# Adding DMAs for the difference and the last sum of each quantized weight unit

### Which function is being tuned?

```python
w = w_fp32.astype(jnp.bfloat16)
w_g = w.reshape(-1, g)                                   # g = 64
scale = jnp.clip(jnp.mean(jnp.abs(w_g), axis=-1, keepdims=True), 1e-08, None)
q = jnp.clip(jnp.round(w_g / scale), -1, 1)
w_hat = (q * scale).reshape(w.shape)
return w + jax.lax.stop_gradient(w_hat - w)
...
x = x + xattn(layernorm(x), ctx, mask, Wq, Wk, Wv, Wo)
gate, up = split(layernorm(x) @ quant(w_gate_up).T)
x = x + rms_norm(silu(gate) * up) @ quant(w_proj).T
```

### What does the change do?

For units 0 to 21 the difference and the last sum leave VectorE. ScalarE writes the negated weight into a new ring `qn`, behind its copy of the scales. GpSimd then issues a DMA that adds the signed value `qd` to it (`deduct`), and a second one that adds the result to the weight (`add`). The sum of unit u - 1 is issued after the difference of unit u. Units 22 and 23 keep both steps on VectorE, and GpSimd makes no sums itself any more. Readers of the weights wait for the landing of the second DMA, and a slot of `qn` is written again only after the sum of the unit six before has landed.

```diff
-POOL_UNITS = 4
+DVE_TAIL = 2
...
+        qn = sb("qn", [P, RING, UNIT], BF16)
...
             def add(u):
-                pool.wait_ge(less_done, u + 1)
-                nc.gpsimd.tensor_tensor(w_ffn[:, u, :], w_ffn[:, u, :], qd[:, u % RING, :], ALU.add
-                                        ).then_inc(w_early, 1)
+                pool.wait_ge(d_acc[u % RING], 16 * (u // RING + 1))
+                pool.dma_start(w_ffn[:, u, :], qn[:, u % RING, :], accum_op=ALU.add).then_inc(w_acc[u % RING], 16)
+
+            def deduct(u):
+                pool.wait_ge(minus_done, u + 1)
+                pool.wait_ge(signed_done, u + 1)
+                pool.dma_start(qn[:, u % RING, :], qd[:, u % RING, :], accum_op=ALU.add).then_inc(d_acc[u % RING], 16)
+
+            def updates(first, end):
+                for u in range(first, min(end, NU - DVE_TAIL)):
+                    deduct(u)
+                    if u:
+                        add(u - 1)
+                if end >= NU - DVE_TAIL:
+                    add(NU - DVE_TAIL - 1)
...
+            updates(0, DVE_AT["rows"] - 1)
             for b in range(B):
                 pool.wait_ge(q_rd[b], 48)
                 pool.wait_ge(k_rd[b], 48)
                 fetch(2 * EARLY + b)
-                pool.wait_ge(max_done, 1)
-                for u in range(b * POOL_UNITS // B, (b + 1) * POOL_UNITS // B):
-                    add(u)
             for b in range(B):
                 pool.wait_ge(m_rd[b], 32)
                 fetch(2 * EARLY + B + b)
             for i in range(2 * EARLY + 2 * B, NU // 2):
                 fetch(i)
+            updates(DVE_AT["rows"] - 1, DVE_AT["o1"] - 1)
             rstd_of(2)
+            updates(DVE_AT["o1"] - 1, DVE_AT["x1"] - 1)
             rstd_of(3)
+            updates(DVE_AT["x1"] - 1, NU)
...
                     A(qs[:, u % RING, :], ps_scale, ACT.Copy).then_inc(scale_done, 1)
+                    if u < NU - DVE_TAIL:
+                        if u >= RING:
+                            act.wait_ge(w_acc[u % RING], 16 * (u // RING))
+                        A(qn[:, u % RING, :], w_ffn[:, u, :], ACT.Copy, scale=-1.0).then_inc(minus_done, 1)
                     if u > 2 * EARLY:
                         size_to(u + 1 + LOOK)
...
             def less(u):
-                if 0 <= u < NU:
+                if NU - DVE_TAIL <= u < NU:
...
             def ready(u):
-                if POOL_UNITS <= u < NU:
-                    dve.wait_ge(less_done, u + 1)
+                if NU - DVE_TAIL <= u < NU:
+                    dve.wait_ge(less_done, u - NU + DVE_TAIL + 1)
...
             def added(u):
-                if u < POOL_UNITS:
-                    dve.wait_ge(w_early, u + 1)
-                else:
-                    dve.wait_ge(w_ready, u - POOL_UNITS + 1)
+                dve.wait_ge(d_acc[u % RING], 16 * (u // RING + 1))
...
             def weights(u):
-                if u < POOL_UNITS:
-                    pe.wait_ge(w_early, u + 1)
+                if u < NU - DVE_TAIL:
+                    pe.wait_ge(w_acc[u % RING], 16 * (u // RING + 1))
                 else:
-                    pe.wait_ge(w_ready, u - POOL_UNITS + 1)
+                    pe.wait_ge(w_ready, u - NU + DVE_TAIL + 1)
```

More of the change, by code:

```diff
@@ L180, in xattn_ffn @@
             "abs_done sum_ps scale_done guard_done above_done")
-        kept_done, signed_done, less_done, w_early, w_ready = many(
-            "kept_done signed_done less_done w_early w_ready")
+        kept_done, signed_done, less_done, minus_done, w_ready = many(
+            "kept_done signed_done less_done minus_done w_ready")
         gu_ps, sil_done, h_done, sq_done, rms_ps, msq_done, rinv_done = many(
@@ L190, in xattn_ffn @@
         raw_ld = [sem(f"raw_ld{i}") for i in range(NU // 2)]
+        d_acc, w_acc = ([sem(f"{n}{r}") for r in range(RING)] for n in ("d_acc", "w_acc"))
         block = ctx.enter_context(nc.Block())
```

### Where does the old version spend its time?

How to read it: one execution, slowest core, us unless ns; L and a number is a source line. 1 busy time by engine, 2 the same in 40 slices (tenths; PEclk the granted TensorE clock), 3 DMA queues, 4 the chain that set the end, 5 groups by cost and what they waited for, 6 DMA issues and landing times.

```text
span 155.5 us, 2159 instructions; the slowest of 8 cores (149.1 to 155.5 us)
## 1 busy us (share of the span) xinstructions
PE 114.0 (73%) x786; PEld 71.3 (46%) x786; DVE 122.2 (79%) x223; ACT 79.3 (51%) x122; POOL 23.6 (15%) x31
## 2 busy tenths in 40 slices
PE   0003939996834376797789899359998999999970
PEld 0002629976312032212223333138998789788630
DVE  0513658966982997999999699779999998978961
ACT  3005617548707225866665614579987874533000
POOL 3450000000753910360000002200000000000130
PEclk9999999999985559569978999857999999999998
DMA  4999999857797808059993000000000000000003
GB/s 106 130 71 268 275 234 246 193 161 171 130 184 244 135 2 135 2 93 164 150 205 69 4 0 0 0 0 0 0 4 2 4 0 0 0 4 0 0 0 105
DMA packets 7559, 13.57 MB, mean 87 GB/s; under 512 B 933, under 2 KB 3300, under 8 KB 7294
## 3 DMA queue, kind: packets, MB, share of 16 engines
q0 software_dynamic: 3264, 6.29, 26.0%
q1 hardware_dynamic: 4286, 7.16, 17.3%
HBM read 18.49 MB, written 1.19 MB: 127 GB/s over the span
## 4 chain that ended last, share of the span: by engine, by line
PE 38%; DVE 26%; DMA 19%; SPq 6%; ACT 5%; issue 4%; POOL 1%; ACTq 0%
PE ps L692 12%; DMA wq_s<-in_wq 12%; PE ps L786 7%; PE ps L893 6%; DMA kst<-k_dram 5%; PE ps L685 3%; DVE qd L458 3%; DVE qd L450 3%; PE ps L774 3%; DVE mx L575 3%; ACT big L367 3%; DVE qd L485 3%; DMA k_dram<-kstage 2%; DVE qd L489 2%; SPq L227 2%
## 5 line engine op out<-in xcount | busy, mean ns | idle before, releaser
L333 ACT ACTIVATE qa<-w_ffn 128x1024 bf16<-128x1024 bf16 x24 | 25.1, 1053 | 21.1 <-DMA w_ffn<-in_w_all 21.1
L342 ACT ACTIVATE qs<-ps 128x1024 bf16<-128x1024 f32 x24 | 24.5, 1022 | 12.1 <-PE ps L685 11.7
L685 PE MATMUL ps<-qa,block 128*128 128x512 bf16 x48 | 17.2, 446 | 17.1 <-ACT qa L333 14.3
L692 PE MATMUL ps<-ctx_s,w_ffn 128*128 128x200 f16 x256 | 24.8, 256 | 0.4 <-DVE big L640 0.4
L692 PEld LDWEIGHTS ps<-ctx_s,w_ffn 128*128 128x128 bf16 x256 | 23.0, 101 | 2.9 <-issue 0.7
L753 PE MATMUL ps<-kst,qst 101*100 101x361 f16 x32 | 9.5, 398 | 10.5 <-DVE mx L575 4.8
L575 DVE TENSOR_REDUCE mx<-ps 100x2 f32<-100x722 f32 x16 | 13.5, 901 | 4.5 <-PE ps L753 4.4
L485 DVE TENSOR_TENSOR qd<-qa,qs 128x1024 bf16<-128x1024 bf16 x24 | 16.4, 683 | 0.0
L489 DVE TENSOR_TENSOR qd<-qd,qs 128x1024 bf16<-128x1024 bf16 x24 | 16.4, 682 | 0.0
L450 DVE SCALAR_TENSOR_TENSOR qd<-w_ffn,qd 128x512 uint32<-128x512 uint32 x24 | 16.4, 682 | 0.0
L458 DVE TENSOR_TENSOR qd<-qd,w_ffn 128x1024 bf16<-128x1024 bf16 x24 | 16.4, 682 | 0.0
(11 more groups left out here) (66 smaller groups left out, 147.8 us busy)
## 6 DMA issues: line engine op xcount, KB each, us to landing
w_ffn<-in_w_all POOLq DMA_DIRECT2D x12, 512.0 KB, 12.0
ctx_s<-in_ctxT SPq DMA_DIRECT2D x2, 722.0 KB, 12.7
wq_s<-in_wq SPq DMA_DIRECT2D x1, 1024.0 KB, 18.1
wo_s<-in_wo SPq DMA_DIRECT2D x1, 1024.0 KB, 8.8
qst<-q_dram SPq DMA_DIRECT2D x6, 100.0 KB, 3.5
kst<-k_dram SPq DMA_DIRECT2D x6, 90.2 KB, 4.8
xs<-in_x SPq DMA_DIRECT2D x2, 200.0 KB
q_dram<-qstage SPq DMA_DIRECT2D x2, 200.0 KB, 3.0
```

What stands on the lines that cost most here:

```text
L333: A(qa[:, u % RING, :], w_ffn[:, u, :], ACT.Abs, scale=2.0).then_inc(abs_done, 1)
L342: A(qs[:, u % RING, :], ps_scale, ACT.Copy).then_inc(scale_done, 1)
L685: last = nc.tensor.matmul(ps[:, e, :], block64[:, :], qa[:, u % RING, e * 512:(e + 1) * 512], start=True, stop=True)
L692: last = nc.tensor.matmul(dst, left, right, start=(i == 0), stop=(i == len(pairs) - 1))
```

### How fast was the old version?

| | |
|---|---|
| median of 3 runs | 157.2 us (157.17 to 157.21) |
| the profiled execution's own time | 157.28 us |
| its span on the slowest core | 155.5 us |
| spans of the 8 cores | 149.1 to 155.5 us |
| TensorE matmul busy | 114.0 us, 73% |
| VectorE busy | 122.2 us, 79% |
| ScalarE busy | 79.3 us, 51% |
| GpSimd busy | 23.6 us, 15% |

### What happened to the run time?

The change makes the kernel slower: 191.4 us (median of 4 runs, 190.34 to 192.68) against 157.19 us in the same call, 34.2 us more.

A forecast was written before the change was run, and what follows sets the result against it. The prediction took GpSimd's queue to decide the change, with ScalarE held by a sum issued behind weight fetches. Its terms: 157.2 + 17.5 - 6.5 + 1.5 + 2 + 1 = 172.7 us; it predicted 172.5 us, between 163 and 185.

The forecast's parts named there:

- relief of VectorE: Stretch from 94 to 118 us: about five units paced by VectorE get 1.36 us shorter each, -6.5 us.
- late wait: Near the end: the sum of unit 20, issued behind the difference of unit 21, may add 1 us.
- TensorE's lower clock behind the stall: Exponentials of the second sequence, after ScalarE's wait: the prediction's sum has no term for a lower clock.
- stall of ScalarE at unit 9: Before the second sequence's exponentials: ScalarE waits from 67.3 to near 87 us for unit 3's sum, about +17.5 us.
- ScalarE's 22 passes: Negated weights of units 0 to 21 on ScalarE: about 1.05 us each, +1.5 us on the chain.
- The adding transfer's own time: GpSimd's queue: an estimated 1.7 us for a 0.26 MB unit at about 156 GB/s.
- The early contention: Before 49 us: early adding transfers meet the stores and loads of keys, +2 us.

### Why was the prediction wrong in size?

The prediction was slower, 172.5 us in a range of 163 to 185; measured were 191.4 us, 34.2 us more than before in place of about 15. The direction and the main mechanism held. Three terms did not: a relief of VectorE of 6.5 us that did not come, a late wait set at 1 us that cost 6.5 us, and TensorE's lower clock behind the stall, which the sum had at nothing.

**The main cause is the stall of ScalarE at unit 9.** The prediction said that ScalarE, before it may overwrite a ring slot, must wait for the sum of unit 3, which GpSimd issues behind the late fetches, from 67.3 to about 87 us. The trace has the wait from 69.9 to 89.2 us, 19.3 us. Put alone into the kernel before, as a wait of ScalarE at that place for the last fetch (17.0 us there), it made the kernel 18.9 us slower. That is over half of the loss, with no added transfer and no added pass. Moving the one sum ahead of the fetches gave about 6 us back and moved the wait to unit 10 (10.4 us), where the slot waits for unit 4.

The sum was issued at 71.55 us and landed 17.7 us later, while the median of the 22 sums was 4.4 us: it lay behind five fetches of 0.52 MB on the same queue. The Trainium skill, DMA: Bandwidth & Descriptors, section "Two DMAs through the same engine are not ordered", says that within one queue of one DMA engine descriptors start in order; the 17.7 us agree.

**The missing term: the clock behind the stall.** The prediction had the exponentials go on at their old pace. In the stall TensorE worked for 1.87 of 19.3 us, and from 91 to 103 us it was granted 0.50 (1.2 GHz) where the kernel before had 1.00 (2.4 GHz); the twelve tiles took 11.55 us in place of 7.98, 3.6 us more. The wait put alone into the kernel before gave 11.57 us, with next to no DMA traffic in that stretch. These are the slowest cores: on the eight cores the tiles took 9.15 to 11.55 us in the changed kernel and 9.29 to 11.57 us with the wait alone, while the kernel before, and every run in which the sum of unit 3 was issued ahead of the fetches, had 7.97 or 7.98 us on all cores. So the loss comes with the stall, and its size, 1.2 to 3.6 us, differs from core to core. The Trainium skill, TensorE: Matmul & The Clock Gate, section "Part 1: The HAM clock gate", gives these two levels, the lower one for an idle and the higher one for a busy array. The levels, and the fall in the stall, agree; the stretch from 91 to 103 us does not, where TensorE was busy for 10.06 of 12 us at the lower one.

**The mis-sized term: the wait for unit 20, set at 1 us.** The prediction saw that the sum of unit 20 is issued behind the difference of unit 21, but not its price. TensorE stood for 3.6 us, and from 173 to 179 us it ran at 0.50. From the first down projection to the end of the last output the slowest core took 37.7 us in place of 31.2: 4.7 us more by the last SiLU and 1.8 us more behind it. With the last six units instead of two left to VectorE, so that units 18 to 21 have no adding transfers, this took 31.2 us again, on all eight cores, and the kernel about 10 us less (182.4 us). So the term was 6.5 us.

**The term that did not come: VectorE's relief, set at -6.5 us.** VectorE was busy for 24 us less, but that shortened the end by little. Between the first product with the inverse sums and the last transposes 1.0 us was saved (7.75 us in place of 8.74). From there to the first down projection the prediction expected the rest. In the kernel before this stretch was paced by VectorE and took 20.0 us; in the changed kernel it took 22.7 us (125.6 to 148.3). The chains of waits in this stretch (start, us, engine, tile, line), first of the kernel before, then of the kernel after:

```profile
103.37 0.60 DVE qd L450
103.97 0.60 DVE qd L485
104.57 0.60 DVE qd L458
```

```profile
126.61 1.02 ACT qs L359
127.63 0.80 ACT qn L363
...
128.47 1.06 ACT qa L350
...
138.78 4.40 PE ps L710 x32
...
144.24 2.77 PE ps L710 x32
```

ScalarE, with the third pass for each unit, was busy for 11.8 of the 12 us from 126 to 138. The negations put alone into the kernel before lengthened this stretch to 21.2 to 21.6 us on the eight cores, with VectorE's work unchanged; the changed kernel has 21.2 to 22.6 us. So with the third pass the stretch is no shorter without VectorE's two steps than with them, and the relief is worth nothing there. On the slowest core the clock adds to it: 32 matmuls of the gate and up products took 4.40 us in place of 2.77, with 0.67 granted from 138 to 143.2 us. The stretch changed its owner and did not get shorter.

**What was sized well.** ScalarE's 22 passes, set at +1.5 us: put alone into the kernel before they cost 1.4 us, though the sum did not see that they also take away VectorE's relief. The adding transfer's own time, set at 1.7 us: GpSimd's queue worked for 107.1 us (56.6% of 189.3) on 17.83 MB; if the fetches took 40.4 us of it for their 6.29 MB, as in the kernel before, 66.7 us are left for 44 transfers, an estimated 1.5 us each. The early contention, set at +2 us: the first scores came 4.75 us late and the scale copy of unit 9 was 2.6 us late.

The account, read off the traces of the slowest cores, whose last outputs lie 33.8 us apart: the first product with the inverse sums came 25.7 us late, where the prediction had 19.5 us for the stall and the early contention. Of these, 21.5 us are the late start of the exponentials (2.6 us the late arrival at the wait), 3.6 us the lower clock in them and 0.6 us what follows. The two stretches that VectorE was to shorten give +1.7 us, where the prediction had -5 us with the passes. The end gives 6.5 us, where it had 1 us.

The order of the transfers does not explain all of it: with them interleaved among the fetches, the inverse deviations ahead and six units left to VectorE, the kernel still took 171.8 us. In that run landings of 4.9 to 11.6 us are still on the chain of waits; what part of those last 14 us is bandwidth stays open.

### What carries over to other kernels?

When work moves from an engine to DMAs, look at the place of each transfer on its queue and at the buffer slot that waits for it: 19 us of waiting came from one 0.26 MB sum behind 2.6 MB of fetches, on an engine that was busy for half of the time. Price a stall with what it does behind itself: with the wait put alone into the kernel before, 15.2 us of delay became 18.8 us on the slowest core, because TensorE came back at half clock. And a stretch paced by one engine is not shortened by relieving it if another, given the replacement work, then fills it.

### What did the runs show of the hardware that was not expected?

The low clock outlasted the stall: in the stretch from 91 to 103 us TensorE was busy for 10.06 of 12 us and still was granted 0.50, while before it was busy for 6.11 of 8 us and had 1.00. An adding transfer of 0.26 MB within SBUF landed 3.3 us after its issue at the least, for an estimated 1.5 us of transfer time, so that difference and sum in a row need some 8 us for a unit (medians 3.5 and 4.4 us).
